# Four-bit feed-forward of a decoder kernel: the input quantised ahead in four wide groups, split between VectorE and GpSimd

### Which function is being tuned?

```python
def fp4_quant_dequant(x):                       # blocks of 16 along the last dimension
    xb = x.reshape(shape[:-1] + (shape[-1] // 16, 16))
    scale = jnp.max(jnp.abs(xb), axis=-1, keepdims=True) / 6.0
    scale = jnp.maximum(scale, jnp.float32(1e-12))
    xn = xb / scale
    idx = jnp.searchsorted(_MID, jnp.abs(xn))   # grid 0, .5, 1, 1.5, 2, 3, 4, 6
    q = _GRID[idx] * jnp.sign(xn) * scale
    return q.reshape(shape)

def fp4_linear(x, w):
    xq = fp4_quant_dequant(x)
    wq = fp4_quant_dequant(w)
    return jnp.einsum('bsk,nk->bsn', xq, wq)

gate = fp4_linear(x, w_gate)                    # 2048 x 256 -> 2048 x 704
y = fp4_linear(x, w_up)
h = jax.nn.silu(gate) * y
return fp4_linear(h, w_down)                    # 2048 x 704 -> 2048 x 256
```

### What does the change do?

All of x is quantised into one buffer `xq` of 16 tiles, in four groups of four tiles (1024 elements a partition). VectorE does the first half for a group (block maxima, scales, reciprocals, the ratio, and the exponent bits); GpSimd does the rest (`finish`: the power of two to round with, an add, a subtract, the product with the scale). Group 0 stands ahead of the weights, group 1 behind them, groups 2 and 3 between step 0 and step 1 on VectorE, and the steps themselves have no quantising of x left. TensorE turns x of tile b+2 behind the turning of `hq` of tile b instead of ahead of it, and ScalarE's copy of it moves behind the three copies of `ht` likewise. TensorE's 16 steps are written out, where 12 of them stood in a loop; ScalarE and VectorE keep the loop. The quantising of weights and of h does the same passes in the same order as before.

```diff
@@ -1970,42 +1970,49 @@
 class Fp4:
 
 
-    def __init__(self, st, width):
-        nb = width // FP4_BLOCK
-        self.amax, self.scale, self.inv = (st.sb(f"fp4_{n}", [P, nb]) for n in ("amax", "scale", "inv"))
-        self.ratio, self.big = (st.sb(f"fp4_{n}", [P, width]) for n in ("ratio", "big"))
+    def __init__(self, st, name, width, scaled=None):
+        nb = (scaled or width) // FP4_BLOCK
+        self.amax, self.scale, self.inv = (st.sb(f"{name}_{n}", [P, nb]) for n in ("amax", "scale", "inv"))
+        if scaled is None:
+            self.ratio, self.big = (st.sb(f"{name}_{n}", [P, width]) for n in ("ratio", "big"))
 
     def run(self, dve, src, out):
-
-        w = src.shape[1]
-        nb = w // FP4_BLOCK
-        blocks = lambda t: t.rearrange("p (n k) -> p n k", k=FP4_BLOCK)
-        spread = lambda t: t.unsqueeze(2).to_broadcast([P, nb, FP4_BLOCK])
-        amax, scale, inv = self.amax[:, 0:nb], self.scale[:, 0:nb], self.inv[:, 0:nb]
-        ratio, big = self.ratio[:, 0:w], self.big[:, 0:w]
-        dve.tensor_reduce(amax, blocks(src), AX.X, ALU.max, apply_absolute_value=True)
+        self.scales(dve, src)
+        dve.drain()
+        self.prepare(dve, src, self.ratio[:, 0:src.shape[1]], self.big[:, 0:src.shape[1]])
+        dve.drain()
+        return self.finish(dve, self.ratio[:, 0:src.shape[1]], self.big[:, 0:src.shape[1]], out)
+
+    def scales(self, dve, src, at=0):
+
+        n = src.shape[1] // FP4_BLOCK
+        amax, scale, inv = (t[:, at:at + n] for t in (self.amax, self.scale, self.inv))
+        dve.tensor_reduce(amax, src.rearrange("p (n k) -> p n k", k=FP4_BLOCK), AX.X, ALU.max, apply_absolute_value=True)
         dve.drain()
         dve.tensor_scalar(scale, amax, 1.0 / 6.0, 1e-12, ALU.mult, ALU.max)
         dve.tensor_scalar(inv, amax, (1 + 2 ** -22) / 6.0, 1e-12, ALU.mult, ALU.max)
         dve.drain()
         dve.reciprocal(inv, inv)
+
+    def prepare(self, dve, src, ratio, big, at=0):
+
+        n = src.shape[1] // FP4_BLOCK
+        blocks = lambda t: t.rearrange("p (n k) -> p n k", k=FP4_BLOCK)
+        dve.tensor_tensor(blocks(ratio), blocks(src), self.inv[:, at:at + n].unsqueeze(2).to_broadcast([P, n, FP4_BLOCK]), ALU.mult)
         dve.drain()
-        dve.tensor_tensor(blocks(ratio), blocks(src), spread(inv), ALU.mult)
-        dve.drain()
-        dve.tensor_scalar(big.bitcast(U32), ratio.bitcast(U32), 0x7F800000, None, ALU.bitwise_and)
-        dve.drain()
-        dve.tensor_scalar(big, big, 1.0, 1.5 * 2 ** 22, ALU.max, ALU.mult)
-        dve.drain()
-        dve.tensor_tensor(ratio, ratio, big, ALU.add)
-        dve.drain()
-        dve.tensor_tensor(ratio, ratio, big, ALU.subtract)
-        dve.drain()
-        return dve.tensor_tensor(blocks(out), blocks(ratio), spread(scale), ALU.mult)
+        return dve.tensor_scalar(big.bitcast(U32), ratio.bitcast(U32), 0x7F800000, None, ALU.bitwise_and)
+
+    def finish(self, eng, ratio, big, out, at=0):
+
+        n = ratio.shape[1] // FP4_BLOCK
+        blocks = lambda t: t.rearrange("p (n k) -> p n k", k=FP4_BLOCK)
+        eng.tensor_scalar(big, big, 1.0, 1.5 * 2 ** 22, ALU.max, ALU.mult)
+        eng.drain()
+        eng.tensor_tensor(ratio, ratio, big, ALU.add)
+        eng.drain()
+        eng.tensor_tensor(ratio, ratio, big, ALU.subtract)
+        eng.drain()
+        return eng.tensor_tensor(blocks(out), blocks(ratio), self.scale[:, at:at + n].unsqueeze(2).to_broadcast([P, n, FP4_BLOCK]), ALU.mult)
 
 
 def l1_ffn_stage(core, name, after):
@@ -2019,6 +2026,7 @@
     CH = [(c * P, min(P, FFN1 - c * P)) for c in range(FFN1_TILES)]
     IN_UNITS = FFN1_TILES
     UNITS = IN_UNITS + 2 * FC
+    XG = 4
     with ExitStack() as ctx:
         st = Stage(core, name, ctx)
         sb, ps, sem = st.sb, st.ps, st.sem
@@ -2026,22 +2034,25 @@
         w_in, w_dn = w["w_in"], w["w_dn"]
         wt_in = sb("wt_in", [P, 2, FC, FFN1_TILES * P])
         wt_dn = sb("wt_dn", [P, FFN1_TILES, DM])
-        fp4 = Fp4(st, 4 * DM)
-        xq, xt = [sb(f"xq{i}", [P, DM]) for i in range(2)], [sb(f"xt{i}", [P, FC, P]) for i in range(2)]
+        fp4, fp4_x = Fp4(st, "fp4", 4 * DM), Fp4(st, "fp4_x", XG * DM, NT * DM)
+        big_x = [sb(f"big_x{i}", [P, XG * DM]) for i in range(2)]
+        xq, xt = sb("xq", [P, NT, DM]), [sb(f"xt{i}", [P, FC, P]) for i in range(2)]
         act_g, h, hq = sb("act_g", [P, FFN1]), sb("h", [P, FFN1]), sb("hq", [P, FFN1])
         ht = sb("ht", [P, FFN1_TILES, P])
         stats, mv, rstd = sb("stats", [P, NT, 6]), sb("mv", [P, NT, 2]), sb("rstd", [P, NT])
         ps_t = ps("ps_t", [P, 2, 4, P])
         ps_g, ps_u = ps("ps_g", [P, 2, 512]), ps("ps_u", [P, 2, 512])
         ps_x, ps_y = ps("ps_x", [P, FC, S]), ps("ps_y", [P, 2, DM])
+        x_ready = sem("x_ready")
         wq_done, wt_done, wt_taken = sem("wq_done"), sem("wt_done"), sem("wt_taken")
         xq_done, xt_done, xt_taken, gu_done, silu_done = sem("xq_done"), sem("xt_done"), sem("xt_taken"), sem("gu_done"), sem("silu_done")
         h_made, hq_done, ht_done, ht_taken = sem("h_made"), sem("hq_done"), sem("ht_done"), sem("ht_taken")
         y_done, y_taken, stats_ready, rstd_ready = sem("y_done"), sem("y_taken"), sem("stats_ready"), sem("rstd_ready")
 
-        def steps(eng, step):
+        def steps(eng, step, between=lambda: None):
 
             step(0, 0, NT - 1, True)
+            between()
             with eng.Fori(0, (NT - 4) // 2) as g:
                 for j in range(2):
                     step(g * 2 + (j + 1), (j + 1) % 2, 3, False)
@@ -2058,6 +2069,11 @@
 
         @block.gpsimd
         def _(pool):
+            for n in range(NT // XG):
+                pool.wait_ge(x_ready, n + 1)
+                rows = xq[:, XG * n:XG * (n + 1), :].rearrange("p a n -> p (a n)")
+                fp4_x.finish(pool, rows, big_x[n % 2][:, :], rows, XG * DM // FP4_BLOCK * n)
+                pool.drain().then_inc(xq_done, XG)
             rstd_on_pool(core, pool, mv, rstd, stats_ready, rstd_ready, 1, NT - 1)
             rstd_on_pool(core, pool, mv, rstd, stats_ready, rstd_ready, 2, 1, NT - 1)
@@ -2081,10 +2097,10 @@
                         mm = pe.transpose(out[0:m, i, :], w_dn[:, c, at:at + m], ident)
                 mm.then_inc(wt_done, 1)
 
-            def turn_x(b, par):
+            def turn_x(b):
                 pe.wait_ge(xq_done, b + 1)
                 for f in range(FC):
-                    mm = pe.transpose(ps_x[:, 0, f * P:(f + 1) * P], xq[par][:, f * P:(f + 1) * P], ident)
+                    mm = pe.transpose(ps_x[:, 0, f * P:(f + 1) * P], xq[:, b, f * P:(f + 1) * P], ident)
                 mm.then_inc(xt_done, 1)
 
             def gate_up(b, par, first=False):
@@ -2103,12 +2119,12 @@
             def step(b, par, left, first):
                 if left >= 1:
                     gate_up(b + 1, 1 - par)
-                if left >= 2:
-                    turn_x(b + 2, par)
                 pe.wait_ge(hq_done, b + 1)
                 for k, (at, m) in enumerate(CH):
                     mm = pe.transpose(ps_t[0:m, k // 4, k % 4, :], hq[:, at:at + m], ident)
                 mm.then_inc(ht_done, 1)
+                if left >= 2:
+                    turn_x(b + 2)
                 pe.wait_ge(ht_taken, b + 1)
                 if not first:
                     pe.wait_ge(y_taken, b)
@@ -2118,11 +2134,13 @@
 
             for u in range(UNITS):
                 turn_weights(u)
-            turn_x(0, 0)
+            turn_x(0)
             pe.wait_ge(wt_taken, UNITS)
             gate_up(0, 0, True)
-            turn_x(1, 1)
-            steps(pe, step)
+            pe.wait_ge(xt_taken, 1)
+            turn_x(1)
+            for b in range(NT):
+                step(b, b % 2, NT - 1 - b, b == 0)
 
         @block.scalar
         def _(act):
@@ -2137,8 +2155,6 @@
             def step(b, par, left, first):
                 if left >= 1:
                     silu(b + 1)
-                if left >= 2:
-                    take_x(b + 2, par)
                 act.wait_ge(ht_done, b + 1)
                 if not first:
                     act.wait_ge(y_done, b)
@@ -2146,6 +2162,8 @@
                 act.activation(ht[:, 4, :], ps_t[:, 1, 0, :], ACT.Copy)
                 m = CH[-1][1]
                 act.activation(ht[0:m, 5, :], ps_t[0:m, 1, 1, :], ACT.Copy).then_inc(ht_taken, 1)
+                if left >= 2:
+                    take_x(b + 2, par)
 
             for u in range(UNITS):
                 act.wait_ge(wt_done, u + 1)
@@ -2171,11 +2189,14 @@
             def tile(b):
                 return core.x[:, bass.ds(b, 1), :].rearrange("p a n -> p (a n)")
 
-            def quantise_x(b, par, first=False):
-                if not first:
-                    dve.wait_ge(xt_done, b - 1)
-                fp4.run(dve, tile(b), xq[par][:, :])
-                dve.drain().then_inc(xq_done, 1)
+            def prepare_x(n):
+                if n >= 2:
+                    dve.wait_ge(xq_done, XG * (n - 1))
```

(16 more changed lines are left out.)

### Where does the old version spend its time?

The page is one execution under the profiler, slowest core; times in us unless marked ns, Lnnn a source line. Parts: engine busy times, 40 slices in busy tenths (PEclk is TensorE's granted clock), DMA queues, the critical chain, the costliest instruction groups (busy, mean ns, idle before and its releaser), DMA issues. The chain is left out here.

```text
span 3160.5 us, 56601 instructions
## 1 busy us (share of the span) xinstructions
PE 2578.1 (82%) x19580; PEld 1835.9 (58%) x19672; DVE 1754.5 (56%) x5733; ACT 1286.5 (41%) x2965; POOL 289.3 (9%) x320
## 2 busy tenths in 40 slices
PE   7999799679579999899478788789719699789875
PEld 5777566479457777566245456556517466555532
DVE  3555555410325556555788767655463266579864
ACT  5777344212126666454211155355403133354432
POOL 0000211100000000200000010111003300111110
PEclk9999999755689999999688899799959799899975
DMA  2000200114130000000100000000113200000000
GB/s 105 1 0 1 69 14 13 46 41 154 54 115 1 1 1 1 30 1 0 42 1 0 33 14 0 10 1 0 56 66 92 56 2 0 8 11 7 7 1 27
DMA packets 35414, 85.42 MB, mean 27 GB/s; under 512 B 11691, under 2 KB 21170, under 8 KB 30518
## 3 DMA queue, kind: packets, MB, share of 16 engines
q1 hardware_dynamic: 32182, 79.18, 7.0%
q0 software_dynamic: 3072, 4.20, 0.8%
HBM read 74.97 MB, written 8.39 MB: 26 GB/s over the span
## 5 line engine op out<-in xcount | busy, mean ns | idle before, releaser
L1298 DVE CUSTOM_DVE_ANT_0 l1a_s_sb<-l1a_ps_s,causal 128x128 f32<-128x128 f32 (+1 forms) x256 | 76.0, 353 | 106.7 <-PE l1a_ps_s L1150 106.6
L820 DVE CUSTOM_DVE_ANT_0 l0x_masked<-l0x_pair,l0x_table 128x256 f32<-128x256 f32 x256 | 90.8, 420 | 62.5 <-PE l0x_pair L540 62.0
L820 DVE CUSTOM_DVE_ANT_0 l1x_masked<-l1x_pair,l1x_table 128x256 f32<-128x256 f32 x256 | 90.7, 420 | 59.2 <-PE l1x_pair L540 58.8
L1288 DVE TENSOR_TENSOR l0a_s_sb<-l0a_s_sb,causal 128x512 f32<-128x512 f32 x64 | 44.8, 699 | 127.7 <-ACT l0a_s_sb L1229 127.7
L1243 ACT ACTIVATE l1a_p_sb<-l1a_s_sb,l1a_row_min 128x128 f32<-128x128 f32 (+1 forms) x256 | 112.5, 444 | 0.2
L2959 ACT ACTIVATE l3x_e<-l3x_pair 128x1024 f32<-128x1024 f32 x64 | 62.1, 1023 | 109.4 <-PE l3x_pair L2860 109.4
L824 DVE TENSOR_REDUCE l2x_peak<-l2x_pair 128x4 f32<-128x1024 f32 x64 | 75.4, 1221 | 37.4 <-PE l2x_pair L540 36.0
L820 DVE CUSTOM_DVE_ANT_0 l3a_masked<-l3a_pair,l3a_table 128x128 f32<-128x128 f32 (+1 forms) x256 | 73.5, 353 | 30.8 <-PE l3a_pair L540 30.4
L1241 ACT ACTIVATE l0a_p_sb<-l0a_s_sb 128x128 f32<-128x128 f32 (+1 forms) x256 | 88.9, 351 | 3.3 <-DVE l0a_s_sb L1288 2.4
L2830 PE MATMUL l3x_pair<-l3x_qz,l3x_kz 32*128 32x256 f32 x1024 | 76.5, 407 | 16.6 <-DVE arena L2997 7.8
L2997 DVE TENSOR_TENSOR arena<-l3x_pair,arena 128x1024 f32<-128x1024 f32 x56 | 68.6, 1225 | 34.2 <-PE l3x_pair L2830 19.0
(11 more groups left out here) (751 smaller groups left out, 6680.8 us busy)
## 6 DMA issues: line engine op xcount, KB each, us to landing
l0f_w<-in_l0f_w_first SPq DMA_DIRECT2D x16, 1024.0 KB, 6.7
l0f_w<-in_l0f_w_second SPq DMA_DIRECT2D x8, 1024.0 KB, 5.8
l2f_wd<-in_l2f_wd SPq DMA_DIRECT2D x8, 768.0 KB
arena<-in_l0f_w_slot SPq DMA_DIRECT2D x2, 2048.0 KB, 8.1
arena<-in_l2a_rpb SPq DMA_DIRECT2D x1, 2144.0 KB
l2a_rpb_t<-in_l2a_rpb_t SPq DMA_DIRECT2D x1, 2144.0 KB, 9.3
ctx_t<-in_ctx_t SPq DMA_DIRECT2D x1, 2048.0 KB, 16.4
l0x_mask_i<-in_l0x_mask SPq DMA_DIRECT2D x8, 256.0 KB, 2.8
```

The lines of the kernel that those rows point to most:

```text
L820: last = dve.tensor_tensor_reduce(masked[:, 2 * half + j, cols], src[:, j, cols], tab, 1.0, -3e38, ALU.add, ALU.max, peak[t % 2][:, i, at: ...
L1298: last = dve.tensor_tensor_reduce(s_sb[t % 2][:, j, cols], ps_s[j][:, cols], core.causal[:, i, 0:KEYS[i]], 1.0, 3e38, ALU.add, ALU.min, ro ...
```

### How fast was the old version?

| What | Value |
|---|---|
| Time, median of 3 (range) | 3166.9 us (3166.33 to 3168.15) |
| The profiled execution: its time, its span | 3162.41 us, 3160.5 us |
| Busy shares of the span: TensorE, VectorE, ScalarE, GpSimd | 82%, 56%, 41%, 9% |
| Stage's first VectorE pass (weights), in the timeline | 1543.49 us |
| First piece of weights, 1024 wide: its first pass to the exponents' pass (L2002 starts), to the end | 1543.49 to 1547.86, to 1552.46 us |
| Last piece of weights ends on VectorE; gate of tile 0 starts on TensorE | 1584.50 us; 1590.13 us |
| h of tile 0 starts; of tile 1; of tile 15 | 1597.57; 1609.60; 1788.33 us |
| 1640 to 1680 us: TensorE busy, VectorE busy, granted clock | 33.31 us, 33.70 us, 0.87 |
| 1760 to 1800 us: the same | 28.91 us, 31.54 us, 0.89 |

### Faster or slower?

Faster: a run takes 0.9% less time than it did.

The changed kernel takes 3138.88 us, median of four (3133.62 to 3144.41), beside 3167.53 us (3166.33 to 3168.85) for the kernel before: a ratio of 0.991 with a 95% interval of 0.989 to 0.9929. The execution that was profiled is the slowest of the four: 3144.41 us.

The account below looks back on a forecast made before the run. The prediction took VectorE to bound the stage's steps, then TensorE at 9.9 us a step. With h of tile 15 33 us earlier, less 4 and 2 us, it gave 28 us net: 3139 us, range 3131 to 3152.

Parts of the forecast that it names:

- What bounds the stage: In the 16 steps: VectorE bounds at 13.07 us a step; without quantising x, about 9.1, so TensorE bounds, taken as 9.9.
- taken off 2 us: At the start of the stage: half-clock stretches cost 2 us of the gain.
- The work ahead of the steps: Ahead of the loop: half a wide group costs VectorE 4.4 to 4.6 us; h of tile 2 starts near 1625.5.
- The price of GpSimd: GpSimd's passes, some 10 us a group, all with slack; 4 us off for VectorE passes slowed on the same memory.
- strongest way to the other side: TensorE at half clock through many steps, GpSimd holding VectorE up: steps near 13 us, front 7 us more, 3174; slower 0.03.
- The sum: Whole kernel: h of tile 15 33 us earlier, 4 and 2 us taken off, net given as 28 us less, 3139 us.
- 33 us less: End of the steps: h of tile 15 starts near 1755 instead of 1788.3, 33 us earlier.

### Why the forecast of 28 us less came true, and which of its terms did not

**The main cause.** The kernel became faster because VectorE quantises four tiles of x in one pass instead of one. By marks inside the traces the stage went from 266.22 to 245.79 us. A narrow tile took VectorE 3.93 us, a group of four takes 9.07 where VectorE does all of it, which is 1.66 us less a tile and 26.6 for 16 tiles. With the rest of the change in place, but the rounding on VectorE instead of GpSimd, going from 1024 back to 256 elements a pass made the stage 26.2 us longer, 271.95 us instead of 245.71, and the whole kernel no faster than before (3169.24 us, ratio 1.0007). Being ahead of the steps gains nothing by itself: narrow and ahead is 5.7 us slower than the 266.22 of the kernel before. With wide passes on VectorE and two of the four groups among the steps the stage took 248.35 us, 2.6 more than the 245.71 with both right behind step 0. Narrow passes with GpSimd's share weren't tried.

**What bounds the stage: right.** The forecast had VectorE as the bound of the 13.07 us step and TensorE as the next one, at 9.7 us by its rows; it took 9.9. The step measured 9.68 us, at a granted clock of 1.00 where it had been 0.87, in 12 of the 13 steps from h of tile 2 to h of tile 15. The first of them took 11.8, partly at half clock, for which the forecast had taken off 2 us. So a step was 0.22 us shorter than forecast, and the forecast some 3 us too cautious in all: without GpSimd's passes h of tile 15 started 210.6 us behind the stage's first pass, where the forecast's terms but the one for GpSimd give 213.5. In the changed kernel with x turned ahead of `hq` again the step became 9.92 us, and with TensorE's side of the change alone, put on the kernel before, the stage stayed at 266.08 us: TensorE's order counts only once VectorE is out of the way.

**The work ahead of the steps: right in its place, and in its size but for GpSimd.** The forecast put h of tile 2 at 82.0 us behind the stage's first pass before any slowing by GpSimd. With GpSimd's passes left out it started at 1631.11, the stage's first pass at 1548.59: 82.5 us. In the changed kernel itself it was 96.5 us.

**The price of GpSimd: the step that failed.** The forecast called GpSimd's work something with slack and took off 4 us for passes of VectorE slowed by it. It cost 13.85 us: the stage is 245.79 us, and 231.94 with GpSimd's four passes a group left out. With those passes on VectorE it is 245.71 us, so the hand-over gained 0.08 us. GpSimd's own time was as forecast, some 10 us a group (1603.08 to 1613.76 us for group 1, by its passes of 3.63, 2.35, 2.35 and 1.93 us); what those passes do to VectorE was sized at 4 us, less than a third of what they cost. It was taken as some slowing; in the trace it is blocking. A VectorE TENSOR_SCALAR, or a VectorE TENSOR_TENSOR with both inputs in SBUF, that began inside a GpSimd TENSOR_TENSOR pass ended only after that pass: 2.67 us where it takes 0.69 by itself, 3.20 and 2.79 where it takes 1.23. It also costs small passes: one over 44 elements a partition took 2.34 us in tile 1's step and is 0.18 us otherwise.

```profile
1630.64 2.35 POOL L2013 TENSOR_TENSOR l1f_xq<-l1f_xq,l1f_big_x 128x1024 f32<-128x1024 f32 x1
1630.70 2.34 DVE L1993 TENSOR_SCALAR l1f_fp_inv<-l1f_fp_amax 128x44 f32<-128x44 f32 x1
...
1635.26 4.04 POOL L2009 TENSOR_SCALAR l1f_big_x<-l1f_big_x 128x1024 f32<-128x1024 f32 x1 [0.20 <-issue]
...
1635.89 1.20 DVE L2003 TENSOR_SCALAR l1f_fp_big<-l1f_fp_ratio 128x704 uint32<-128x704 uint32 x1
...
1637.76 0.89 DVE L2011 TENSOR_TENSOR l1f_fp_ratio<-l1f_fp_ratio,l1f_fp_big 128x704 f32<-128x704 f32 x1
...
1639.44 2.38 POOL L2011 TENSOR_TENSOR l1f_xq<-l1f_xq,l1f_big_x 128x1024 f32<-128x1024 f32 x1
...
1639.69 2.87 DVE L2015 TENSOR_TENSOR l1f_hq<-l1f_fp_ratio,l1f_fp_scale 128x704 f32<-128x704 f32 x1
```

These rows are of the changed kernel's timeline in tile 1's step: the 2.34 and the 2.87 us pass of VectorE both end behind the GpSimd TENSOR_TENSOR pass that they met. The Trainium skill says in "SBUF — State Buffer", section "Who interferes with whom", that the two engines share a pair of ports, that whichever issues first holds it for the whole instruction, and that the other fully blocks. The GpSimd TENSOR_TENSOR rows agree, with the 2.34 us above. Its sentence that a VectorE instruction with two SBUF inputs contends with a GpSimd instruction that reads SBUF isn't borne out by GpSimd's TENSOR_SCALAR: during its 3.63 us from 1551.69 a VectorE product of two SBUF inputs took 1.23 us, and during its 4.04 us from 1635.26 an add of two SBUF inputs of 704 elements took 0.89, both as they do alone. There the measurement decides. GpSimd's TENSOR_SCALAR isn't free either: the 1.20 us pass above, begun 0.63 us behind its start, takes 0.53 by itself.

The forecast had named such a hold-up as its strongest way to the other side, together with a TensorE that stays at half clock. The hold-up came, though no pass was held for longer than the GpSimd pass that it met; the half clock through many steps didn't, and the kernel was faster all the same.

**The sum.** By the forecast's own terms, 33 us less 4 and 2, the net is 27 us and not the 28 that it gave. By the stage alone the change gives 20.4 us: 10 us more for GpSimd, some 3 less for the steps. The median of the whole time is 28.65 us lower, but it holds the other eleven stages too, and those move from one execution to the next: the issue of the weights of layer 1's attention, in stages that no kernel here changes, came between 884.6 and 892.3 us in the eight traces. The profiled execution gained 18.0 us (3162.41 to 3144.41). Beside the later runs the kernel before had medians of 3164.46 and 3166.12 us, from which 3138.88 is 25.6 and 27.2 us away. So the direction and the mechanism of the steps were forecast, but that the median fell on the forecast number is luck: two errors of opposite sign leave the stage some 7 us short of its terms, and the median made them up outside this stage or in executions without a trace. Whether the other three executions lost less to GpSimd, or had faster stages elsewhere, no trace shows.

### What carries over to other kernels?

Work that moves from VectorE to GpSimd isn't free even where GpSimd is idle 90% of the time: count a GpSimd TENSOR_TENSOR pass as a stop for VectorE's TENSOR_SCALAR passes, and for those with two SBUF inputs, that it meets, and put it where VectorE waits anyway (not tried here). Where a chain of small passes bounds an engine, first make the passes wider: with narrow passes, all on VectorE, the rest of the change gained nothing here. Once the bound has moved, measure the stage by marks inside the trace, for the whole time of a long kernel hides 10 us.

### What did the runs show of the hardware?

- A VectorE pass of two SBUF inputs costs 0.42 us for 256 elements a partition and 1.23 for 1024: 1.05 ns an element and 0.15 us of its own. The Trainium skill, "VectorE: DVE Perf Modes", section "The TRN2 errata — SBUF-src ops pay a fixed extra latency per instruction", has a measured fixed term of about 150 cycles at 0.96 GHz, which is 0.16 us; these rows agree.
- Kinds of pass that GpSimd's TENSOR_TENSOR did not hold up: a block maximum (TENSOR_REDUCE, 0.89 us at 1611.00) and a product with one input in PSUM (0.89 us at 1610.02), both begun inside GpSimd's pass of 2.35 us from 1609.34 in the changed kernel.
- GpSimd's passes got longer too where the two engines met: its product with the scale took 2.73 us beside VectorE's passes (from 1561.06) and 1.93 otherwise.
- GpSimd's TENSOR_SCALAR of two operations on 1024 elements took 3.63 us, longer than its TENSOR_TENSOR of the same size (2.35), where on VectorE it is the shorter one (0.69 beside 1.23).
- The 12 products of a down product took 3.05 us, at the 2.4 GHz level (granted clock 1.00), wherever TensorE's wait for `hq` ahead of them was at most 1.37 us in the eight traces. Behind waits of 1.68 to 10.28 us they took 4.5 to 5.8 us, as TensorE spent part of them at half clock.
